# Values projected in three fp32r passes with the tokens on the partitions, and evacuations moved between ScalarE and VectorE, in a six-layer local-attention kernel

### Which function is being tuned?

```python
DIM, DEPTH, HEADS, DIM_HEAD, WINDOW, DIM_INNER = 128, 6, 16, 64, 32, 341
def attn_layer(x, Wqkv, qs, ksc, Wo):
    q, k, v = split(x @ Wqkv)                 # 16 heads of 64 each
    q, k = l2norm(q) * qs, l2norm(k) * ksc    # then rotary, scaled by position
    ...
    out = local_attention(q, k, v)            # windows of 32 tokens look at their own
    return out @ Wo                           # and the previous window: softmax(8 q.k) @ v
def ffn_layer(x, g, bln, W1, b1, W2, b2):
    a, gate = split(layernorm(x, g, bln) @ W1 + b1)
    return a * gelu(gate) @ W2 + b2
for i in range(DEPTH):
    x = attn_layer(shift_tokens(x), Wqkv[i], q_scale[i], k_scale[i], Wo[i]) + x
    x = ffn_layer(shift_tokens(x), ln_g[i], ln_b[i], W1[i], b1[i], W2[i], b2[i]) + x
```

### What does the change do?

Values of layers 1 to 5 are projected in three fp32r passes with all 128 tokens of a unit on the partitions, one bank for each half of the columns; layer 0 uses one plain fp32 matmul for each half. Their weights are split into `vh` (ScalarE) and `vl` (GpSimd), one piece of 128x512 per unit. `v_even` is filled and a displaced copy `v_moved` is made by three or four DMAs per half instead of four per unit; `v_odd` gives way to `v_tile`, `v_moved`; `pT` and the running states `xs` have fewer buffers. Both halves now belong to the same body: the first comes first on TensorE, the second in front of the scores, and ScalarE evacuates the second after the GELU instead of between the GELU's table load and the GELU. The first transposes of queries and keys are issued ahead of the feed-forward norm's centring matmul. The last queries (chunk 2) are evacuated by VectorE after the gated product (`hidden`), where ScalarE did it before; their transpose changes place with that of the last keys (chunk 3). The second half of the split of next layer's query and key weights moves to the end of ScalarE's body.

```diff
-BODY_PROJECTIONS = (("v", 0, 1), ("qk", 0, 0), ..., ("v", 1, 0))
+BODY_PROJECTIONS = (("v", 0, 1), ("v", 1, 1), ("qk", 0, 0), ...)
 # projection
-            for half in range(2):
-                mm = nc.tensor.matmul(proj_bank[b][64 * half:64 * half + 64, :],
-                                      xs[:, 2 * layer, t * P + 64 * s:t * P + 64 * s + 64],
-                                      wv[:, layer % 2, half * 512:(half + 1) * 512], start=True, stop=True)
-            mm.then_inc(v_mm[s], 1)
+            if layer == 0:
+                nc.tensor.matmul(dst, shifted(0, t), wv[:, 0, c], start=True, stop=True).then_inc(v_mm[half], 1)
+                return
+            nc.tensor.matmul(dst, xh[:, t, :], v_hi, start=True, stop=False)
+            nc.tensor.matmul(dst, xh[:, t, :], v_lo, start=False, stop=False)
+            nc.tensor.matmul(dst, xl[:, t, :], v_hi, start=False, stop=True).then_inc(v_mm[half], 1)
 # copies, for each half b of a unit
+            sync.wait_ge(v_evac[b], n + 1)
+            sync.dma_start(v_even[at:at + DH, 2 * t + 1, :, :], v_tile[WIN:3 * WIN, b, :, :]).then_inc(copied[t], 16)
+            sync.dma_start(v_even[at + WIN:at + DH, 2 * t, :, :], v_tile[0:WIN, b, :, :]).then_inc(copied[t], 16)
+            sync.dma_start(v_moved[at:at + DH, :, :], v_tile[far:far + DH, b, :, :]).then_inc(copied[t], 16)
+            if t == 0:
+                sync.dma_start(v_even[at:at + WIN, 2, :, :], v_tile[3 * WIN:P, b, :, :]).then_inc(copied[1], 16)
 # TensorE, body n (the new order)
             if live(n - 1):
                 project_v(n - 1, 0)
+                keep_busy_first(n - 1, 4)
+                transpose_qk(n - 1, 1)
+            if live(n - 2):
+                norm_centre(n - 2)
+            if live(n - 1):
+                transpose_qk(n - 1, 0)
+                keep_busy_first(n - 1, 2)
+            if live(n - 2):
+                norm_var(n - 2)
+            if live(n - 1):
+                project_v(n - 1, 1)
                 score(n - 1, 0)
...
-                transpose_qk(n - 1, 2)
                 transpose_qk(n - 1, 3)
+                transpose_qk(n - 1, 2)
 # ScalarE, body n
+                evac_v(n - 1, 0)
...
+                norm_square(n - 2)
...
+                evac_qk(n - 1, 1)
+                evac_qk(n - 1, 0)
                 norm_root(n - 2)
                 inverse_norms(n - 1, 1)
                 gelu_table(n - 2)
-                evac_v(n - 1, 0)
                 gelu(n - 2)
-                evac_qk(n - 1, 2)
+                evac_v(n - 1, 1)
                 evac_qk(n - 1, 3)
...
                 stage_high(n)
                 split_high(n, 0)
+                split_v_high(n)
...
-                split_high(n, 1)
...
                 squares(n, 2)
+                split_high(n, 1)
 # VectorE, body n
                 full_bias(n - 2, 0)
+                subtract(n - 1, 0)
                 full_bias(n - 2, 1)
                 hidden(n - 2)
-                subtract(n - 1, 0)
+                evac_qk(n - 1, 2)
                 residual2(n - 2)
 # GpSimd, body n
                 bias_column(n - 1)
+                split_v_low(n - 1)
                 split_low(n - 1, 1)
```

More of the change, by code:

```diff
@@ L47 @@
 UNITS = DEPTH * TILES
-STATES = 2 * DEPTH + 1
+STATES = 4
 VW = DH + 1
@@ L56 @@
 QK_COLS = 2 * INNER
-BODY_LAGS = 2
-BODY_TRANSPOSES = (("qk", 2, 1), ("qk", 3, 1), ("p", 0, 1), ("p", 1, 1), ("o", 0, 1), ("o", 1, 1), ("qk", 1, 0), ("qk", 0, 0))
-BODY_PROJECTIONS = (("v", 0, 1), ("qk", 0, 0), ("qk", 1, 0), ("qk", 3, 0), ("qk", 2, 0), ("v", 1, 0))
+BODY_LAGS = 3
+BODY_TRANSPOSES = (("qk", 1, 1), ("qk", 0, 1), ("qk", 3, 1), ("qk", 2, 1), ("p", 0, 1), ("p", 1, 1), ("o", 0, 1), ("o", 1, 1))
+BODY_PROJECTIONS = (("v", 0, 1), ("v", 1, 1), ("qk", 0, 0), ("qk", 1, 0), ("qk", 3, 0), ("qk", 2, 0))
 LAST_CHUNK = 2
@@ L99, in build @@
         wts |= {name: sb(whole, name, [P, 2, QK_COLS], F32R) for name in ("wh", "wl")}
+        wts |= {name: sb(whole, name, [P, 2, INNER], F32R) for name in ("vh", "vl")}
         loaded = {name: sem(whole, f"{name}_dma") for name in ("shared",)}
@@ L293, in mixer_sync @@
             load_raw(sync, wts, loaded, w_qk, 1, k)
+        for half in range(2):
+            load_v(sync, wts, loaded, w_v, 1, half)
     def mixer_gpsimd(pool):
@@ L626, in build_layers @@
         wts[k] for k in ("wraw", "wh", "wl", "wv", "wo", "w1", "w2", "cols", "tab", "centre", "mask"))
-    qk, sqr, qT, pr, kT, v_odd, v_even, hd, ident_b, mask_b = (
-        room[k] for k in ("qk", "sqr", "qT", "pr", "kT", "v_odd", "v_even", "hd", "ident_b", "mask_b"))
+    vh, vl = wts["vh"], wts["vl"]
+    qk, sqr, qT, pr, kT, v_tile, v_moved, v_even, hd, ident_b, mask_b = (
+        room[k] for k in ("qk", "sqr", "qT", "pr", "kT", "v_tile", "v_moved", "v_even", "hd", "ident_b", "mask_b"))
     xh = sb(ctx, "xh", [P, 2, P], F32R)
@@ L639, in build_layers @@
     mx = sb(ctx, "mx", [P, 2, PAIRS])
-    pT = sb(ctx, "pT", [P, 2, PAIRS, P])
+    pT = sb(ctx, "pT", [P, PAIRS, P])
     rs = sb(ctx, "rs", [P, 2, PAIRS])
@@ L687, in build_layers @@
     v_mm = sems("v_mm", 2)
+    v_split_hi = sem(ctx, "v_split_hi")
+    v_split_done = sem(ctx, "v_split_done")
     v_evac = sems("v_evac", 2)
-    ve_dma = sems("ve_dma", TILES)
+    copied = sems("copied", TILES)
     pv_mm = sems("pv_mm", 2)
@@ L702, in build_layers @@
     y_stats, y_centred, y_root, y_out, stored = (sem(ctx, name) for name in ("y_stats", "y_centred", "y_root", "y_out", "stored"))
-    N_F, N_VE = 6, 4 * 16
+    N_F, N_COPIED = 6, (6 * 16, 8 * 16)
     N_ACT = 4
@@ L728, in y, with v_halves @@
     def y(t):
-        return (proj_bank[PJ["v", UNITS - 1, 1][0]] if t == 0 else score_bank[0])[:, 0:P]
+        return (proj_bank[PJ["v", UNITS - 1, 0][0]] if t == 0 else score_bank[0])[:, 0:P]
     def shifted(state, t):
-        return xs[:, state, t * P:(t + 1) * P]
+        return xs[:, state % STATES, t * P:(t + 1) * P]
+    def v_halves(n):
+        if n // 2 + 1 >= DEPTH or n == 0:
+            return ()
+        return (0, 1) if n == 1 else (n % 2,)
     def halves(t):
@@ L739, in layers_sync, with value_copies @@
     def layers_sync(sync):
[L740 to L747, removed]
-            for half in range(2):
[L749 to L753, removed]
+        def value_copies(n, b):
+            t, at = n % 2, DH * b
+            sync.wait_ge(v_evac[b], n + 1)
+            if n:
+                sync.wait_ge(pv_mm[1], n)
+            far = DH * (1 - b)
+            sync.dma_start(v_even[at:at + DH, 2 * t + 1, :, :], v_tile[WIN:3 * WIN, b, :, :]).then_inc(copied[t], 16)
[3 more added lines that the diff above has]
+                sync.dma_start(v_even[at:at + WIN, 2, :, :], v_tile[3 * WIN:P, b, :, :]).then_inc(copied[1], 16)
         def raw_piece(layer, k):
@@ L766, in v_piece @@
             if layer < DEPTH:
-                if layer >= 2:
-                    sync.wait_ge(v_mm[1], 2 * (layer - 1))
+                if layer == 2:
+                    sync.wait_ge(v_mm[half], 2)
+                else:
+                    sync.wait_ge(v_split_done, 2 * (layer - 2) - 1 + half)
                 load_v(sync, wts, loaded, w_v, layer, half)
@@ L791, in layers_sync @@
         sync.wait_ge(proj_mm[3], 1)
-        v_piece(1, 0)
-        v_piece(1, 1)
+        value_copies(0, 0)
         sync.wait_ge(qk_tr[0], 1)
@@ L796, in layers_sync @@
         o_piece(1, 1)
-        even_values(0)
+        value_copies(0, 1)
         sync.wait_ge(qk_tr[3], 1)
@@ L804, in layers_sync @@
         raw_piece(2, 1)
+        value_copies(1, 0)
         sync.wait_ge(qk_tr[0], 2)
@@ L807, in layers_sync @@
         raw_piece(2, 3)
-        even_values(1)
+        value_copies(1, 1)
+        v_piece(2, 0)
+        v_piece(2, 1)
         for layer in range(1, DEPTH):
@@ L815, in layers_sync @@
             raw_piece(layer + 2, 2)
+            value_copies(n, 0)
             sync.wait_ge(qk_tr[0], n + 1)
-            v_piece(layer + 1, 0)
-            even_values(n)
+            v_piece(layer + 2, 0)
+            value_copies(n, 1)
             sync.wait_ge(qk_tr[3], n + 1)
-            v_piece(layer + 1, 1)
+            v_piece(layer + 2, 1)
             n = 2 * layer + 1
@@ L845, in split_low, with split_v_low @@
                                         ALU.subtract).then_inc(split_done[k], 1)
+        def split_v_low(n):
+            layer = n // 2 + 1
+            for half in v_halves(n):
+                pool.wait_ge(v_split_hi, 2 * layer - 1 + half)
+                c = slice(512 * half, 512 * half + 512)
+                nc.gpsimd.tensor_tensor(vl[:, layer % 2, c], wv[:, layer % 2, c], vh[:, layer % 2, c].bitcast(F32),
+                                        ALU.subtract).then_inc(v_split_done, 1)
         def rope_add(n, k):
@@ L877, in layers_gpsimd @@
             if live(n - 1):
+                rope_norm(n - 1, 0)
+                rope_add(n - 1, 3)
                 floor_sums(n - 1, 1)
                 rope_add(n - 1, 2)
+                rope_norm(n - 1, 3)
```

(89 more changed lines are left out.)

39 lines of the change are left out of this document (8 added, 31 removed).

### What did one profiled run look like?

How to read it: one execution, slowest core, us unless ns; L and a number is a source line. 1 busy time by engine, 2 the same in 40 slices (tenths; PEclk the granted TensorE clock), 3 DMA queues, 4 the chain that set the end, 5 groups by cost and what they waited for, 6 DMA issues and landing times.

```text
span 268.9 us, 10583 instructions; the slowest of 8 cores (266.8 to 268.9 us)
## 1 busy us (share of the span) xinstructions
PE 248.3 (92%) x4337; PEld 177.8 (66%) x4337; DVE 191.7 (71%) x386; ACT 194.5 (72%) x404; POOL 149.0 (55%) x171
## 2 busy tenths in 40 slices
PE   8998899989989988988989999899899899989784
PEld 3864355767677667667667677776786676767553
DVE  2799846958859768678689589597696795785433
ACT  3693547697796795895895986977977849749454
POOL 6500794765755844944936937657549267156000
PEclk9999999999999999999999999999999999999999
DMA  6995234170451551431441423501413401101200
GB/s 121 216 296 160 73 116 114 19 219 6 129 130 40 109 136 44 120 98 41 132 115 51 138 74 110 150 25 44 101 41 93 112 2 25 41 2 22 62 12 10
DMA packets 13999, 23.87 MB, mean 89 GB/s; under 512 B 2176, under 2 KB 6144, under 8 KB 13952
## 3 DMA queue, kind: packets, MB, share of 16 engines
q1 hardware_dynamic: 13808, 23.13, 33.3%
q10 hardware_dynamic: 144, 0.07, 0.1%
HBM read 17.47 MB, written 0.13 MB: 65 GB/s over the span
## 4 chain that ended last, share of the span: by engine, by line
PE 71%; ACT 11%; issue 7%; DVE 6%; POOL 3%; DVEq 0%; ACTq 0%; POOLq 0%
PE psum L976 15%; PE psum L1058 8%; PE psum L1036 8%; PE psum L965 7%; PE psum L1083 5%; PE psum L941 4%; PE psum L1009 4%; PE psum L943 3%; PE psum L942 3%; ACT L187 3%; PE psum L324 2%; PE psum L1067 2%; PE psum L938 2%; ACT kT L1226 2%; POOL qk L851 2%
## 5 line engine op out<-in xcount | busy, mean ns | idle before, releaser
L851 POOL TENSOR_TENSOR qk<-qk 128x512 f32<-128x512 f32 x48 | 61.4, 1280 | 34.1 <-DVE qk L1355 34.1
L1355 DVE TENSOR_TENSOR qk<-psum,tab 128x1024 f32<-128x1024 f32 x48 | 58.4, 1219 | 3.7 <-ACT sqr L1186 3.4
L874 POOL TENSOR_TENSOR qk<-qk,rn 128x512 f32<-128x512 f32 x48 | 49.1, 1043 | 9.0 <-ACT rn L1201 6.9
L844 POOL TENSOR_TENSOR wl<-wraw,wh 128x512 fp32r<-128x512 f32 x20 | 25.6, 1281 | 40.1 <-ACT wh L1171 40.1
L187 ACT ACT_TABLE_LOAD x29 | 37.2, 1283 | 1.7 <-PEq L1580 1.2
L1247 ACT COPY oT<-psum 128x512 f32<-128x512 f32 x24 | 14.1, 586 | 24.2 <-PE psum L976 23.6
L1186 ACT ACTIVATE sqr<-psum 128x512 f32<-128x512 f32 x48 | 28.5, 593 | 4.2 <-PE psum L943 2.3
L1362 DVE TENSOR_REDUCE ss<-sqr 128x8 f32<-128x512 f32 x48 | 31.4, 675 | 0.0
L1369 DVE TENSOR_REDUCE mx<-psum 128x8 f32<-128x512 f32 x24 | 16.6, 691 | 15.1 <-PE psum L1009 14.8
L976 PE MATMUL psum<-first,qk 128*128 128x128 f32 x192 | 26.3, 276 | 0.7 <-POOL qk L874 0.6
L965 PE MATMUL psum<-wv,xs 128*64 128x512 f32 x96 | 25.9, 617 | 0.1
(11 more groups left out here) (167 smaller groups left out, 494.0 us busy)
## 6 DMA issues: line engine op xcount, KB each, us to landing
wraw<-in_w_qk SPq DMA_DIRECT2D x24, 256.0 KB, 4.1
v_even<-v_odd SPq DMA_DIRECT2D x36, 130.0 KB, 2.4
wv<-in_w_v SPq DMA_DIRECT2D x12, 256.0 KB, 3.2
wo<-in_w_o SPq DMA_DIRECT2D x12, 256.0 KB, 3.2
w<-in_w SPq DMA_DIRECT2D x12, 170.5 KB, 3.2
w<-in_w SPq DMA_DIRECT2D x6, 192.0 KB, 2.8
v_even<-v_odd SPq DMA_DIRECT2D x12, 65.0 KB, 2.1
pr<-in_rope SPq DMA_DIRECT2D x1, 256.0 KB, 5.4
```

Source lines behind the costliest of these rows:

```text
L851: nc.gpsimd.tensor_tensor(c, c, s[:, :, ::-1, :], ALU.add).then_inc(rope_added[k], 1)
L874: nc.gpsimd.tensor_tensor(h, h, w, ALU.mult).then_inc(qk_done[k], 1)
L1355: nc.vector.tensor_tensor(qk[:, k, :, :].rearrange("p w (h d) -> p w h d", d=DH), src, table, ALU.mult).then_inc(roped[k], 1)
```

### How fast was the old version?

| what | value |
|---|---|
| time, median of 3 runs | 272.24 us (271.6 to 273.12) |
| the profiled execution's own time | 270.7 us |
| its span | 268.9 us (cores 266.8 to 268.9) |
| TensorE (PE) busy | 248.3 us, 92% |
| ScalarE (ACT) busy | 194.5 us, 72% |
| VectorE (DVE) busy | 191.7 us, 71% |
| GpSimd (POOL) busy | 149.0 us, 55%; one split of 128x512 takes 1281 ns |
| the chain that ended last, by engine | PE 71%, ACT 11%, issue 7%, DVE 6%, POOL 3% |
| DMA `v_even<-v_odd` | 48 issues, 2.1 to 2.4 us to landing |
| granted TensorE clock | full in all 40 slices |

### Faster or slower?

The edit hardly moved the run time (+0.46%).

The changed kernel takes 274.18 us (median of 8 runs, 273.89 to 275.29) and the one before 273.03 us (8 runs beside them, 271.6 to 273.95): ratio 1.0046, 95% interval 1.0024 to 1.0069. It is slower by about half a per cent, 1.3 us, where 267.0 us was forecast, 5.2 us less than before.

A forecast was written before the change was run, and what follows sets the result against it. ScalarE, from the first value projection until the probabilities, and TensorE for the rest take turns bounding an 18.6 us body. 0.3 + 0.5 - 0.3 = 0.5 us over 11 bodies gives 272.24 - 5.2 = 267.0 us, range 261.5 to 272.5.

The forecast's parts named there:

- 0.5 us a body, about 5 us: Net saving per body from TensorE and ScalarE gains less the added split (0.3 + 0.5 - 0.3), over 11 bodies.
- the shorter value projection: TensorE: three fp32r passes, 0.83 us, replace a 1.01 us block of values; 0.2 to 0.3 us a body counts.
- the added split: ScalarE, ahead of the probabilities' evacuation: 0.61 us of work, expected to cost 0 to 0.3 us a body.
- Its sum for ScalarE: Queries' copy leaving ScalarE's stretch, about 0.52 us, against the centring matmul's wait and held-up copies: 0.4 to 0.5 us a body.
- the two costs: Centring matmul waits for half of 0.87 us of transposes; the square holds up the copies behind it about 0.3 us.
- Nearly nothing from the start and end: Outside the 11 bodies, the program's start and end were expected to add nearly nothing to the change in time.
- should land just before the values are used: Value copies by DMA start about 1 us later than before, yet were expected to land in time for the attention.
- the rival: Later value copies, queued one behind another, hold up attention 0.8 us in each body: 276 us; chance of slower 0.15.
- only brings the GELU forward: ScalarE: the value copy moved behind the GELU stays in the stretch, so the move was given no saving or cost.

### Why was the prediction wrong?

The measured outcome is a gain in the steady bodies that new waits for DMA eat up. The largest single one is a wait of ScalarE for layer 2's value weights, 3.0 us on the average core (1.7 to 3.9), which cost 3.9 us of one body. On the average core of the profiled executions the ten later bodies are 4.7 us shorter in sum, the interval between the first two units' norms is 3.9 us longer, and what lies ahead of it 2.4 us longer. The sum is +1.6 us, and the time rose by 0.46%.

- **"0.5 us a body, about 5 us": right in size, in part by luck.** Ten bodies went from 187.4 to 182.6 us. But 2.7 of the 4.7 us come from two bodies that took about 19.3 us in the kernel before and 18.0 us in the changed one; the other eight gained about 0.26 us each. Why the two were long was not tried; they are shorter by 0.9 us each also with the queries' copy back on ScalarE. For the ordinary bodies the cause is known. In a kernel without the stall named below and with layer 1's value weights issued late, putting only the last queries' copy back on ScalarE raised the time by 3.6 us, and most undisturbed bodies took 18.5 to 18.7 us, as before the change. The forecast gave this copy 0.52 us. What it gave to the shorter value projection (0.2 to 0.3 us) and took for the added split (0 to 0.3 us) comes to nothing net by the same run; neither was measured alone. The block of values did fall from 1.01 to 0.77 us.
- **Its sum for ScalarE does not come out of its own figures.** It gained 0.52 us by the queries' copy, and took off half of 0.87 us (the centring matmul behind transposes) and 0.3 us (the square ahead of the copies). That is no gain, where 0.4 to 0.5 us was written. ScalarE's way from the feed-forward norm's square to the exponential became 0.74 us shorter (7.52 to 6.78 us) in the bodies compared, and 0.5 us in every other body, so the two costs did not show there.
- **"Nearly nothing from the start and end": this step failed.** The change needs the value weights split ahead of their use, and so needs their transfer a body earlier. On the core looked at it issues layer 2's transfer 1.4 us ahead of the split, behind three value copies. ScalarE then stood 1.7 to 3.9 us on each of the eight cores, and on six of them TensorE's granted clock fell to 0.50 to 0.56 of full speed in one stretch of 2 us behind the gap; the interval is 23.0 us on these and 21.6 us on the two whose clock stayed full. With only this split moved one body later the interval returned from 22.7 to 19.2 us and the ratio from 1.0046 to 0.9975, 1.9 us; the same move in a kernel that issued layer 1's value weights late took 2.6 us off. The forecast costed the split as 0.61 us of work and never asked when its input lands. The program of the DMA queue had the answer: the two transfers stand directly behind `value_copies(1, 1)`. Issuing them earlier was not tried.
- **The value copies "should land just before the values are used": failed in part.** The forecast priced them as the rival at 0.8 us in each body, 276 us. They hold single bodies, at different places on different cores: in one body of the slowest core the last copy took 3.65 us to land, where the median of the copies before was 2.1 to 2.4 us. With the stall gone, leaving out all value copies and the waits for them took another 2.8 us off: ratio 0.9856 against 0.9959 with them. So the copies weigh as much in the time as the stall. How much of this the kernel before pays for its own copies was not measured; no DMA stood in its chain.
- **Why only 1.1 us of gain is left with the stall gone and layer 1's value weights issued late:** the average core's span is 2.8 us shorter than before, but that of the slowest core only 1.7 us, since the cores lie 4.8 us apart where they lay 2.9 us apart. Without value copies they lie 3.6 us apart. The time also rose against the slowest core's span (2.4 us over it, where it was 1.8 us), and the cause of that is open.
- **The value copy behind the GELU "only brings the GELU forward": undersized.** It was counted as nothing. With it put back before the GELU an undisturbed interval rose from 17.96 to 18.44 us and the ratio from 0.996 to 1.008, although the copies then start earlier and the waits for the displaced values fall from 1.9 to 2.8 us on all eight cores to 0.3 to 1.5 us on four.
- **Still open:** the 2.4 us ahead of the first norm's square (the first mark, at 55.0 us where it was 52.6), of which one core with a mark at 58.8 us makes up 0.5. Issuing layer 1's value weights late again changed the time by nothing measurable (1.0056 against 1.0046). With this and the split moved the mark stands at 53.8 us, and without value copies at 52.7 us, as before, so 1.0 us of it goes with them. ScalarE's wait for layer 1's query and key weights ahead of the mark is 1.25 us on the average core, where it was 0.12. It is 0.2 to 0.3 us in the two kernels with the value weights late, but 0.7 us in the one that left them where they are, so the link is not shown.

The Trainium skill, "DMA: Bandwidth & Descriptors", section "Rules for kernel authors", advises: "Issue the DMA early, do compute, wait on its semaphore late". The trace agrees: issued 1.4 us ahead, the transfer cost 3.33 us of waiting.

On the clock: behind 2.9 us with TensorE idle the granted clock fell to 0.56 and 0.58 on one core, so mostly 1.2 GHz; on another it stayed at 1.00 behind an idle time as long. By the Trainium skill, "TensorE: Matmul & The Clock Gate", Part 1, the throttled state is the default and activity releases it; the rows agree, since TensorE was busy 1.82 and 2.00 us of the two slow stretches of 2 us, and the clock is at 1.00 in the one behind them.

### What carries over to other kernels?

When a change inserts a preparation step (a split, a cast) ahead of a use, write down for every layer, the first two above all, when its input is issued and when it lands. An engine that runs its program in a fixed order stops for a late input, with all that stands behind it: here 3.33 us of waiting for one transfer held up the probabilities' copy, and with it the attention. A gain averaged over bodies says little where transfers reach each core at another time: ask which core is slowest, and what holds it. Before crediting a faster matmul, undo each half of the change by itself: here putting one 0.6 us copy back on ScalarE took the gain of the ordinary bodies away, with the faster matmul still in place.

### What did the runs show of the hardware?

- A copy within SBUF of 130 KB landed in 2.3 us at best and up to 6.0 us on the slowest core of the changed kernel, with weight transfers on the same 16 engines. The kernel before had a median of 2.4 us for copies of this size, and none of its copies took over 4.2 us on any core.
- Waits for DMA differ between cores that run the same program on the same chip: in one profiled execution ScalarE's wait for layer 2's value weights was 1.7 us on one core and 3.9 us on another, and the cores' spans spread over 5.4 us. Over all executions the spread is 5.5 us, against 2.9 us for the kernel before.
- A gap on TensorE can cost twice: eight transposes behind a wait of 1.66 us took 2.14 us, at a granted clock of 0.52, where eight took 0.87 us at full clock.
- The clock does not fall behind every such gap: in one execution TensorE stood 2.6 to 3.5 us on each of the eight cores for the same late transfer. The granted clock fell to 0.50 to 0.56 in one stretch of 2 us on six cores, one of them behind 2.57 us, and stayed at 1.00 on two, behind 2.81 and 2.88 us. It cost those six about 1.3 us more.
